# The experts' rows of seven token tiles summed by TensorE instead of VectorE at the end of a gated mixture-of-experts layer

## The chip, the cores and the metric

The kernel runs on one core of one Trainium2 chip. A core has TensorE (PE; its weight loads are shown apart as PEld), VectorE (DVE), ScalarE (ACT), GpSimd (POOL), SyncE (SP, here a queue of transfers), and 16 DMA engines between HBM and the on-chip memory SBUF. TensorE writes its results into PSUM, which has eight banks. The metric is the time of one execution on the device, in microseconds, as the median of several runs.

## The reference

Sixteen batches of 128 tokens with 256 features go through two gated residual steps. T = 2048 tokens in all, handled as 16 token tiles of 128.

```python
x = x + tanh(g_xattn[0]) * xattn(layernorm(x), ctx)          # 16 heads of 16, quantised q, k, v and attention
x = x + tanh(g_ffn[0]) * ffn(layernorm(x))

def ffn(hidden):                                             # E = 32 experts, K = 4 of them for each token
    scores = sqrt(softplus(flat @ router_w.T))
    _, idx = top_k(scores + expert_bias, 4)
    topv = take_along_axis(scores, idx); topv = topv / (topv.sum(-1) + 1e-20)
    out = sum over e of probs[:, e] * (silu(g_e) * u_e) @ down_e.T    # g_e, u_e clipped to +-7
    return out + the same with the shared expert
```

What matters here is the last sum: each token's result is x plus the shared expert's row plus four experts' rows, each times its own share (the tanh gate and the halving of silu are folded into the shares).

## The kernel before

The program has one instruction stream for each engine, written out by hand, with semaphores between them. `Queue.wait_ge` leaves out a wait that the same engine has already passed. There are three stages. In the first the keys and values are made. In the second (until about 880 us) attention runs over 256 pairs of token tile and head, with the routing of finished token tiles beside it; the normed rows of each token are scattered by POOL into `x_rows` in HBM, sorted by expert. In the third the experts run.

The third stage is a loop over 111 tiles of 128 rows: 16 shared tiles and 95 expert tiles (`TILES`). A tile is turned on PE (`turn_rows`, L675), copied by ACT (L1333), multiplied with the gate and up weights (`gate_up`, L703), clipped on DVE (L1157), given its tanh on ACT (L1338), multiplied on DVE (L1163, L1166), multiplied with the down weights (`down`, L711: an f32 product of 128x128 with 128x256, which the profile shows as two MATMUL records), and copied by ACT from the bank into `y_sb` (L1345), from where SP stores it to `y_rows` in HBM (L1692). The parts of a tile are staggered over six steps of the loop (`LAGS`). The bank of a down product is 6 or 2, turned rows are in banks 0 and 1, gate and up in 4 and 5, and bank 7 serves the tables. The weights of all experts are in SBUF (`W`, with 33 slots: the shared expert and 32 others); for tiles whose expert is known only at run time ACT first copies the gate and up weights aside (`hold_weights`, L1328).

Beside the loop POOL gathers the results back: 64 indirect transfers (L1616), one for each token tile t and choice k, each of 128 rows of 256 words, into 64 places in SBUF that are free by then (`yg`, `place_of`). `GATHERS` gives their order: token tiles 0 and 1 first, then by the number of finished expert tiles that each needs. Before each of them POOL waits until that many tiles have landed in HBM (`y_landed`, counted by SP). Each gather raises `yg_in` of its group of `add_order`.

DVE adds the rows to `x_sb` with one SCALAR_TENSOR_TENSOR for each (t, k): x_sb[t] = yg * share[t, k] + x_sb[t] (`add_rows`, L1181). The 8 additions of token tiles 0 and 1 (`SURE` = 2) stand inside the loop, and the other 56 behind it, in the groups of `add_order`: tiles 2 and 3, tiles 4 and 5, tiles 6 to 8, and then tiles 9 to 15 (`EARLY` = 9) for k = 0, for k = 1, for k = 2 and for k = 3. Each raises `row_added`; SP stores a token tile to `out` (L1704) when the addition of its last k is counted, in the order of t from 0 to 15.

Of the kernel before, what the change touches and what calls it, by code (L numbers as in the profile page):

```python
# [90 lines left out]
def build(nc, io):  # L91
# [12 lines left out]
    with ExitStack() as ctx:  # L104
# [217 lines left out]
        ADDED = [[0], [1], [2, 3], [4, 5], [6, 7, 8]]  # L322
        add_order = [[(t, k) for k in range(K) for t in tiles] for tiles in ADDED] + [[(t, k) for t in range(EARLY, NT)] for k in range(K)]
        add_group = {tk: n for n, group in enumerate(add_order) for tk in group}
        add_place = {tk: n for n, tk in enumerate(tk for group in add_order for tk in group)}

        def bank(k):
            return banks[:, k, :]
# [9 lines left out]
        rows_in, bias3_out = sem("rows_in"), sem("bias3_out")  # L338
        ctx_in = [sem(f"ctx_in{n}") for n in range(4)]
        ident_made, ones_made, iota_made, zero_made = sem("ident_made"), sem("ones_made"), sem("iota_made"), sem("zero_made")  # L340
        rows_zero, zero_st = sem("rows_zero"), sem("zero_st")
        gate_mm, gate_out = sem("gate_mm"), sem("gate_out")
        stats_out, var_eps, rstd_all_out = sem("stats_out"), sem("var_eps"), sem("rstd_all_out")
        item_mm, item_read, item_whole, item_full = sem("item_mm"), sem("item_read"), sem("item_whole"), sem("item_full")
# [2 lines left out]
        v_mm, v_out, v_max, v_scale, v_biased = sem("v_mm"), sem("v_out"), sem("v_max"), sem("v_scale"), sem("v_biased")  # L347
        v_rounded, v_turned, v_int_out = sem("v_rounded"), sem("v_turned"), sem("v_int_out")
        vsum_mm, vsum_read, vsum_done = sem("vsum_mm"), sem("vsum_read"), sem("vsum_done")
        wp_scaled, words_filled = sem("wp_scaled"), sem("words_filled")  # L350
        x_normed, x_turned, xqT_out, q_mm, q_copied = sem("x_normed"), sem("x_turned"), sem("xqT_out"), sem("q_mm"), sem("q_copied")
        q_scale, q_hi, q_cut = sem("q_scale"), sem("q_hi"), sem("q_cut")
        q_turned = [sem(f"q_turned{n}") for n in range(QR)]
# [26 lines left out]
        places_out, row_keys_out, pick_out, moved_out = sem("places_out"), sem("row_keys_out"), sem("pick_out"), sem("moved_out")  # L380
        y_landed, y_ready = sem("y_landed"), sem("y_ready")
        yg_in = [sem(f"yg_in{n}") for n in range(len(add_order))]
        row_added, out_st = sem("row_added"), sem("out_st")

        pe, dve, act, pool, sp = (Queue(e) for e in (nc.tensor, nc.vector, nc.scalar, nc.gpsimd, nc.sync))
        vstep, pstep = Steps(dve, dve_step), Steps(pool, pool_step)
# [271 lines left out]
        def tensor_experts(slot):  # L658
# [57 lines left out]
            for i in range(len(TILES) + LAGS - 1):  # L716
# [6 lines left out]
                else:  # L723
                    next(tables, None)

        def tensor_tables():
            s = Slots()
            pe.wait_ge(mask_out, len(GROUPS))
            pe.wait_ge(logit_out, NT)
            pe.wait_ge(keys_raw, len(GROUPS))  # L730
            for t in range(NT):
                ins = nc.tensor.matmul(post_bank[:, 0:E], ones_sq[:], mask[:, t, :], start=(t == 0), stop=(t == LAST))
            ins.then_inc(count_mm, 1)
            yield from s.upto(NAMED_AT)
# [197 lines left out]
        def vector_route(s, g):  # L932
# [33 lines left out]
            if own:  # L966
                dve.wait_ge(half_bits, g + 1)
                first_root(nc.vector, vstep, w_2)
                for _ in range(3):
                    vstep(nc.vector.tensor_tensor(w_4, w_2, w_2, ALU.mult))  # L970
                    vstep(nc.vector.scalar_tensor_tensor(out=w_4, in0=w_4, scalar=-0.5, in1=w_1, op0=ALU.mult, op1=ALU.mult))
                    vstep(nc.vector.scalar_tensor_tensor(out=w_2, in0=w_4, scalar=1.5, in1=w_2, op0=ALU.add, op1=ALU.mult))
                vstep(nc.vector.tensor_tensor(score_e[:, rows_of, :], w_2, w_1, ALU.mult))
                dve.wait_ge(gate_out, 2)
                dve.wait_ge(fillers, 5)
                nc.vector.tensor_tensor(choose[:, 0:n, 0:E], score_e[:, rows_of, :],
                                        bias_e[:].unsqueeze(1).broadcast_to([P, n, E]), ALU.add).then_inc(choose_out, 1)
            for i in range(n):
# [3 lines left out]
            ins.then_inc(top_out, 1)  # L982
            if own:
                dve.wait_ge(top_out, g + 1)
                dve.wait_ge(fillers, 5)
                nc.vector.tensor_copy(top4[:, 0:n, 0:K], top[:, 0:n, 0:K]).then_inc(top4_out, 1)
            for i in range(n):
                yield from s.upto(103 + i)
# [157 lines left out]
        def vector_experts(slot):  # L1146
# [41 lines left out]
            for i in range(len(TILES) + LAGS - 1):  # L1188
# [7 lines left out]
                    next(tables, None)  # L1196
                if i in sure_at:
                    add_rows(sure_at[i])
            for n in range(SURE, len(add_order)):
                add_rows(n)  # L1200

# [93 lines left out]
        def scalar_attention():  # L1295
            beside = Beside()
            beside.start(scalar_values())
            act.wait_ge(words_filled, 1)
            for i in range(U + LAG_V):
                a, v = i - LAG_X, i - LAG_V  # L1300
                if query_at(i) is not None:
                    beside.start(scalar_query(query_at(i)))
                for half in range(2):
                    if 0 <= a < U:
                        scalar_exp(a, half)
                    beside.slot()
                    if half == 0:
                        beside.slot()
                if v >= 0 and v % H == H - 1:
                    beside.start(scalar_after(v // H))  # L1310
                beside.slot()
            return beside.slot

        def scalar_experts(slot):
# [32 lines left out]
            for i in range(len(TILES) + LAGS - 1):  # L1347
# [3 lines left out]
                if i < ROUTE_STEPS:  # L1351
                    for _ in range(ROUTE_SLOTS):
                        slot()

        def gpsimd_constants():
# [21 lines left out]
        def gpsimd_late_constants():  # L1379
# [4 lines left out]
            nc.gpsimd.memset(minus_offset[:], -OFFSET).then_inc(zero_made, 1)  # L1384
            nc.gpsimd.iota(iota_i[:], pattern=[[REGION, E]], base=0, channel_multiplier=0).then_inc(iota_made, 1)
            nc.gpsimd.iota(lane_i[:], pattern=[[0, 1]], base=0, channel_multiplier=1).then_inc(iota_made, 1)
            nc.gpsimd.memset(zero_rows[:], 0.0).then_inc(rows_zero, 1)
            pool.wait_ge(iota_made, 2)
            nc.gpsimd.tensor_copy(region0[:], iota_i[:]).then_inc(iota_made, 1)
            nc.gpsimd.tensor_copy(lane[:], lane_i[:]).then_inc(iota_made, 1)  # L1390
# [2 lines left out]
            nc.gpsimd.tensor_scalar(key0[:], region0[:], -1.0, BIG, ALU.mult, ALU.add).then_inc(iota_made, 1)  # L1393
            nc.gpsimd.affine_select(out=before[:], in_=ones_sq[:], compare_op=ALU.is_gt, fill=0.0,
                                    base=0, pattern=[[1, P]], channel_multiplier=-1).then_inc(iota_made, 1)
            nc.gpsimd.memset(words[:, :, 0:WIDE * P], 0x6400).then_inc(words_filled, 1)
            nc.gpsimd.memset(choose[:], SENT).then_inc(fillers, 1)
            nc.gpsimd.memset(top4[:], SENT).then_inc(fillers, 1)

# [73 lines left out]
        def gpsimd_route(s, g):  # L1473
# [29 lines left out]
            if not own:  # L1503
                yield from s.upto(78)
                pool.wait_ge(half_bits, g + 1)
                first_root(nc.gpsimd, pstep, w_2)
                for _ in range(3):
                    for _ in newton(nc.gpsimd, pstep, w_1, w_2, w_4):
                        yield from s.upto(s.n + 1)
                pstep(nc.gpsimd.tensor_tensor(score_e[:, rows_of, :], w_2, w_1, ALU.mult))  # L1510
                yield from s.upto(86)
                pool.wait_ge(fillers, 5)
                pool.wait_ge(gate_out, 2)
                pool.wait_ge(chosen_out, g)
                nc.gpsimd.tensor_tensor(choose[:, 0:n, 0:E], score_e[:, rows_of, :],
                                        bias_e[:].unsqueeze(1).broadcast_to([P, n, E]), ALU.add).then_inc(choose_out, 1)
# [127 lines left out]

        def sync_zero_rows(n):

            sp.wait_ge(rows_zero, 1)
            nc.sync.dma_start(io["x_rows"].rearrange("(e r) d -> r e d", e=E)[0:P, 2 * n:2 * n + 2, :],
                              zero_rows[:].unsqueeze(1).broadcast_to([P, 2, D])).then_inc(zero_st, 16)

# [22 lines left out]
        def sync_experts(asked):  # L1673
# [26 lines left out]
                    if 0 <= i - lag < NTILE:  # L1700
                        part(i - lag)
            for t in range(NT):
                sp.wait_ge(row_added, add_place[t, K - 1] + 1)
                nc.sync.dma_start(io["out"].rearrange("(n p) d -> n p d", p=P)[t], x_sb[:, t, :]).then_inc(out_st, 16)  # L1704
            sp.wait_ge(out_st, 16 * NT)

# [70 lines left out]
```

## Time and profile before

| | us |
|---|---|
| median of 3 runs | 1114.2 |
| lowest and highest | 1113.41, 1119.46 |
| profiled execution, its own time | 1123.12 |
| its span in the trace | 1121.8 |
| TensorE's granted clock, mean over the span | 0.945 of full |

The profiled execution is one run, and its times below are counted in us from the start of its span. A row of the timeline gives the start, the length, the engine, the source line and the operation, what is written and read by the program's names, the count of instructions merged into the row, and in brackets the idle time before it with what ended it. The granted clock is 1.00 at 2.4 GHz and 0.50 at 1.2 GHz.

### The profile page before, as it was taken

How to read it: one execution, taken by the hardware profiler on the slowest of the kernel's cores; microseconds unless marked ns; L12 is line 12 of the kernel's file. 1: busy time of each engine (PE TensorE's matmuls, PEld its weight loads, DVE VectorE, ACT ScalarE, POOL GpSimd, SP SyncE). 2: the span in 40 equal slices, each digit the busy share in tenths (PEclk: the TensorE clock that was granted, in tenths of full speed). 3: DMA queues.
4: the chain of work that ended last, by engine and by line, in shares of the span. 5: the costliest groups of instructions: out<-in, count | busy, mean ns of one | idle time of the engine just before them, and what ended most of it. 6: DMA issues, size and time to landing. Idle time of an engine off the chain costs nothing.

```text
span 1121.8 us, 26574 instructions
## 1 busy us (share of the span) xinstructions
PE 934.6 (83%) x9056; PEld 551.7 (49%) x9056; DVE 945.8 (84%) x2077; ACT 798.2 (71%) x1506; POOL 640.2 (57%) x974
## 2 busy tenths in 40 slices
PE   5836999898998889989898889988897598989990
PEld 2412444444444444444444444444444486978880
DVE  5968899998999989988898989998897489765658
ACT  1326888897888869888897878889697133567870
POOL 4653445454554685677554776768758147044577
PEclk9959999999999989999999999999999699998995
DMA  5624998999988969998999969999889533557784
GB/s 189 115 54 81 155 188 147 185 196 176 197 151 168 170 127 162 181 197 161 177 171 157 169 121 161 167 174 172 133 146 176 203 103 112 158 162 214 207 242 133
DMA packets 501040, 181.24 MB, mean 162 GB/s; under 512 B 458279, under 2 KB 491303, under 8 KB 500906
## 3 DMA queue, kind: packets, MB, share of 16 engines
q1 hardware_dynamic: 493128, 160.36, 73.7%
q0 software_dynamic: 6144, 16.79, 5.5%
q10 hardware_dynamic: 1634, 2.39, 0.6%
q8 instruction: 73, 1.20, 0.5%
q14 instruction: 61, 0.50, 0.1%
HBM read 39.10 MB, written 27.13 MB: 59 GB/s over the span
## 4 chain that ended last, share of the span: by engine, by line
DVE 26%; PE 24%; POOL 12%; issue 12%; DMA 12%; ACT 10%; SPq 3%; ACTq 1%; POOLq 0%; DVEq 0%
DVE hmax L876 18%; PE banks L533 10%; DMA pT<-words 6%; ACT words L1272 6%; PE banks L703 3%; POOL pU L1450 3%; DMA xn<-y_rows,choose 2%; DMA y_rows<-pU 2%; POOL x_rows L1541 2%; PE banks L557 2%; PE banks L711 2%; PE banks L493 2%; PE banks L564 1%; PE banks L675 1%; DVE words L1166 1%
## 5 line engine op out<-in xcount | busy, mean ns | idle before, releaser
L1272 ACT ACTIVATE words<-banks,nbias,sq 128x1024 uint8<-128x1024 f32 x512 | 614.3, 1206 | 130.9 <-PE banks L533 111.7
L876 DVE TENSOR_REDUCE hmax<-banks 128x1 f32<-128x512 f32 x1024 | 645.1, 682 | 54.5 <-PE banks L533 51.6
L533 PE MATMUL banks<-arena,qT 128*128 128x512 bf16 x2048 | 550.7, 387 | 63.6 <-DVE hmax L876 48.2
L533 PEld LDWEIGHTS banks<-arena,qT 128*128 128x128 bf16 x2048 | 172.5, 98 | 299.6 <-DVE hmax L876 176.6
L1450 POOL CAST pU<-pT 128x1024 bf16<-128x1024 uint8 x256 | 264.3, 1040 | 59.1 <-PE banks L564 27.3
L557 PEld LDWEIGHTS banks<-arena,pT 128*128 128x128 f16 x2048 | 102.9, 96 | 107.7 <-ACT x2T L1286 19.2
L557 PE MATMUL banks<-arena,pT 128*128 128x16 bf16 x2048 | 116.1, 170 | 46.9 <-ACT x2T L1286 11.8
L1443 POOL TENSOR_TENSOR nb_t<-umax,sq 128x2 f32<-128x2 f32 x128 | 24.9, 195 | 216.1 <-DVE umax L881 215.4
L559 PE MATMUL banks<-v_corr,minus_offset 128*128 128x16 f16 x1024 | 101.2, 169 | 0.0
L1272 ACT ACTIVATION_READ_ACCUMULATOR words<-banks,nbias,sq 128x1 f32 x512 | 100.6, 197 | 0.0
L559 PEld LDWEIGHTS banks<-v_corr,minus_offset 128*128 128x128 f16 x1024 | 83.7, 97 | 20.0 <-issue 1.5
L703 PE MATMUL banks<-pT,arena 128*128 128x128 f32 x640 | 88.2, 282 | 5.0 <-DVE words L1157 4.9
L564 PE MATMUL banks<-arena,pU 128*128 128x16 bf16 x2048 | 88.3, 169 | 2.8 <-POOL pU L1450 2.8
L1157 DVE TENSOR_SCALAR words<-banks 128x256 f32<-128x256 f32 x111 | 47.0, 424 | 48.1 <-PE banks L703 45.9
L703 PEld LDWEIGHTS banks<-pT,arena 128*128 128x128 f32 x640 | 80.4, 197 | 6.9 <-DVE words L1157 6.2
L1541 POOL DMA_INDIRECT x_rows<-xn,pos_i x64 | 65.9, 1030 | 25.2 <-DVE pos_i L1011 12.8
L1338 ACT ACTIVATE words<-words 128x128 f32<-128x128 f32 x111 | 34.5, 311 | 61.3 <-DVE words L1157 61.3
L711 PE MATMUL banks<-arena,words 128*128 (+1 forms) x222 | 70.0, 400 | 7.8 <-DVE words L1166 5.0
L564 PEld LDWEIGHTS banks<-arena,pU 128*128 128x128 bf16 x2048 | 69.4, 96 | 3.1 <-POOL pU L1450 3.1
L1333 ACT COPY pT<-banks 128x256 f32<-128x256 f32 x111 | 40.8, 368 | 16.9 <-PE banks L675 16.9
L1166 DVE TENSOR_TENSOR words<-words 128x128 f32<-128x128 f32 x111 | 40.7, 367 | 3.8
L711 PEld LDWEIGHTS banks<-arena,words 128*128 128x128 f32 x222 | 34.7, 196 | 10.8 <-DVE words L1166 8.0
(301 smaller groups left out, 1040.3 us busy)
## 6 DMA issues: line engine op xcount, KB each, us to landing
arena<-in_experts SPq DMA_DIRECT2D x33, 384.0 KB, 4.7
pT<-x_rows SPq DMA_DIRECT2D x95, 128.0 KB
y_rows<-pU SPq DMA_DIRECT2D x95, 128.0 KB
pT<-words SPq DMA_TRANSPOSE x256, 4.0
x_rows<-zero_rows SPq DMA_DIRECT2D x16, 256.0 KB, 3.1
xn<-in_ctxT ACTq DMA_DIRECT2D x4, 512.0 KB, 7.3
out_y<-x_sb SPq DMA_DIRECT2D x16, 128.0 KB, 1.8
x_sb<-in_x SPq DMA_DIRECT2D x1, 1920.0 KB, 14.4
```

The lines of the kernel that those rows point to most:

```text
L533: return nc.tensor.matmul(out, qT[:, t % QR, h, :], kT[:, h // 2, k0:k0 + 512], start=True, stop=True)
L557: nc.tensor.matmul(bank(7)[:, cols], pT[:, u % NB, kt, :], v_int[:, kt, cols], start=(kt == 0), stop=False)
L559: nc.tensor.matmul(bank(7)[:, cols], minus_offset[:], v_corr[:, kt // 2, cols], start=False, stop=False)
L564: ins = nc.tensor.matmul(bank(7)[:, cols], pU[:, u % NU, c, two, :], v_int[:, WIDE + 2 * c + two, cols], start=False, stop=(c == PACKED - ...
L703: ins = nc.tensor.matmul(gate_up_bank(j)[:, half * P:(half + 1) * P], w, xgT[:, j % NXT, c, :], start=(c == 0), stop=(c == C - 1))
L711: nc.tensor.matmul(bank(6 if j % 2 == 0 else 2)[:, 0:D], hid[:, j % R, :], weights_of(j, 2 * C * I, FE), start=True, stop=True).then_inc(t ...
L876: nc.vector.tensor_reduce(hmax[:, u % MR, m:m + 1], bank(j % 3), AX.X, ALU.max).then_inc(max_out, 1)
L1157: nc.vector.tensor_scalar(gu[:, j % R, :], gate_up_bank(j)[:, 0:2 * I], 7.0, -7.0, ALU.min, ALU.max).then_inc(t_clip, 1)
L1166: nc.vector.tensor_tensor(hid[:, q, :], hid[:, q, :], gu[:, q, I:2 * I], ALU.mult).then_inc(t_hid, 1)
L1272: nc.scalar.activation(out, banks[:, b0:b0 + 2, :].rearrange("p m (n o) -> p (m n) o", o=1), ACT.Exp, bias=nbias[:, u % MR:u % MR + 1], sc ...
L1450: nc.gpsimd.tensor_copy(pU[:, u % NU], turned_bytes[:, u % NB]).then_inc(p_unpacked, 1)
L1541: nc.gpsimd.indirect_dma_start(out=io["x_rows"], out_offset=bass.IndirectOffsetOnAxis(ap=pos_i[:, t, k:k + 1].bitcast(U32), axis=0), in_=x ...
```

## The change

Token tiles 2 to 8 (`SUMMED`) are no longer added by DVE one row at a time. Behind the loop ACT makes, for each of their 28 pairs (t, k), a diagonal matrix: the identity `ident` times the column share[t, k], 128x128 in f32, written into `diagonals`, which lies over the slots 1 to 5 of `W`. PE multiplies each diagonal with the gathered rows, four products for a token tile summed in one bank (banks 0 to 6 for tiles 2 to 8). DVE then adds each bank to `x_sb` with one TENSOR_TENSOR, behind its additions of tiles 9 to 15 for k = 0 to 2 and ahead of those for k = 3. ACT starts when all down and gate products are done; PE starts when ACT's last copies are done, and waits for each diagonal and for each group of gathers.

SP's stores keep their order; `added_when` gives the new counts of `row_added`. Two semaphores are given up to make room for two new ones: `rows_zero` becomes the fifth count of `zero_made`, and `words_filled` the fourth of `fillers`, so that the two waits behind those count 6.

```diff
+        SUMMED = range(SURE, EARLY)
+        by_tensor = [(t, k) for t in SUMMED for k in range(K)]
+        by_vector = [tk for group in add_order for tk in group if tk[0] not in SUMMED]
+        add_place = {tk: n for n, tk in enumerate(by_vector)}
+
+        SUMS_AT = len(by_vector) - (NT - EARLY)
+        diagonals = W[:, 1:6, :].rearrange("p o f -> p (o f)")
+
+        def added_when(t):
+
+            if t in SUMMED:
+                return SUMS_AT + t - SURE + 1
+            return add_place[t, K - 1] + 1 + (len(SUMMED) if add_place[t, K - 1] >= SUMS_AT else 0)
...
@@ tensor_experts
+            pe.wait_ge(t_copy, len(TILES))
+            pe.wait_ge(t_clip, len(TILES))
+            pe.wait_ge(t_out, NTILE)
+            pe.wait_ge(need_out, 1)
+            for n, (t, k) in enumerate(by_tensor):
+                pe.wait_ge(diag_out, n + 1)
+                pe.wait_ge(yg_in[add_group[t, k]], 16 * len(add_order[add_group[t, k]]))
+                ins = nc.tensor.matmul(bank(t - SURE)[:, 0:D], diagonals[:, n * P:(n + 1) * P], yg[place_of[t, k]],
+                                       start=(k == 0), stop=(k == K - 1))
+                if k == K - 1:
+                    ins.then_inc(sum_mm, 1)
...
@@ vector_experts
-            for n in range(SURE, len(add_order)):
+            for n in range(len(ADDED), len(add_order) - 1):
                 add_rows(n)
+            for t in SUMMED:
+                dve.wait_ge(sum_mm, t - SURE + 1)
+                dve.wait_ge(t_shared, t + 1)
+                nc.vector.tensor_tensor(x_sb[:, t, :], x_sb[:, t, :], bank(t - SURE)[:, 0:D], ALU.add).then_inc(row_added, 1)
+            add_rows(len(add_order) - 1)
...
@@ scalar_experts
+            act.wait_ge(t_down, len(TILES))
+            act.wait_ge(t_gu, len(TILES))
+            act.wait_ge(share_out, 1)
+            for n, (t, k) in enumerate(by_tensor):
+                nc.scalar.activation(diagonals[:, n * P:(n + 1) * P], ident[:], ACT.Copy,
+                                     scale=share[:, t, k:k + 1]).then_inc(diag_out, 1)
...
@@ gpsimd_late_constants
-            nc.gpsimd.memset(zero_rows[:], 0.0).then_inc(rows_zero, 1)
+            nc.gpsimd.memset(zero_rows[:], 0.0).then_inc(zero_made, 1)
...
-            nc.gpsimd.memset(words[:, :, 0:WIDE * P], 0x6400).then_inc(words_filled, 1)
+            nc.gpsimd.memset(words[:, :, 0:WIDE * P], 0x6400).then_inc(fillers, 1)
...
@@ sync_experts
-                sp.wait_ge(row_added, add_place[t, K - 1] + 1)
+                sp.wait_ge(row_added, added_when(t))
```

## Rows read from the trace of the kernel before

**Rows 1.** The page: busy time, share of the span and instructions of each engine.

```profile
PE 934.6 (83%) x9056; PEld 551.7 (49%) x9056; DVE 945.8 (84%) x2077; ACT 798.2 (71%) x1506; POOL 640.2 (57%) x974
```

**Rows 2.** The timeline of the last 30 us, all engines.

```profile
1094.39 1.13 PE L711 MATMUL banks<-arena,words 128*128 x4 [0.45 <-ACT pU L1345]
1094.51 1.67 DVE L1181 SCALAR_TENSOR_TENSOR x_sb<-xn,share,x_sb 128x256 f32<-128x256 f32 x4
...
1096.30 0.68 ACT L1345 COPY pU<-banks 128x256 f32<-128x256 f32 x2 [1.89 <-DMA y_rows<-pU]
...
1097.75 1.22 POOL L1616 DMA_INDIRECT xn<-y_rows,choose  x1 [0.30 <-SPq L1696]
...
1099.28 15.53 POOL L1616 DMA_INDIRECT xn<-y_rows,choose  x1 [0.30 <-issue]
...
1112.71 1.27 DVE L1181 SCALAR_TENSOR_TENSOR x_sb<-xn,share,x_sb 128x256 f32<-128x256 f32 x3
...
1118.21 1.27 DVE L1181 SCALAR_TENSOR_TENSOR x_sb<-xn,share,x_sb 128x256 f32<-128x256 f32 x3
```

**Rows 3.** Line 1181: duration in ns (min/median/max), first and last start, form.

```profile
L1181 DVE SCALAR_TENSOR_TENSOR x_sb<-xn,share,x_sb x20: 476/480/485, 1009.3 to 1119.0; 128x256 f32<-128x256 f32 x20
```

**Rows 4.** Waits from 1094 to 1122: us in total, times, longest.

```profile
DVE x_sb L1181 <- DMA xn<-y_rows,choose: 2.6, 1, 2.6
ACT pU L1345 <- DMA y_rows<-pU: 1.9, 1, 1.9
```

**Rows 5.** Busy time by stretch: PE, PEld, DVE, ACT, POOL, clock, DMA, GB/s.

```profile
1100.00:1105.00 5.00, 0.00 (x0) 0.00 (x0) 5.00 (x14) 0.00 (x0) 5.00 (x1) 0.50 0.53 178
```

**Rows 6.** Line 1616: ns on POOL for ten gathers; landing of all.

```profile
L1616 POOL DMA_INDIRECT pT<-y_rows,choose x10: 942/946/953, 1043.5 to 1082.3; - x10
...
DMA to landing us min/median/max: 3.2/3.9/17.3
```

**Rows 7.** Lines 891, 1338 and 1345: duration in ns (min/median/max).

```profile
L891 DVE TENSOR_TENSOR xn<-banks,norm x16: 414/416/425, 154.2 to 874.5; 128x256 f32<-128x256 f32 x16
...
L1338 ACT ACTIVATE words<-words x111: 309/311/330, 890.3 to 1093.6; 128x128 f32<-128x128 f32 x111
...
L1345 ACT COPY pU<-banks x95: 352/362/381, 929.0 to 1096.6; 128x256 f32<-128x256 f32 x95
```

**Rows 8.** Groups by line, whole kernel: busy us, mean ns, idle before.

```profile
L1226 ACT ACT_TABLE_LOAD x1 | 1.3, 1283 | 5.1 <-issue 5.1
```

**Rows 9.** Timeline of PE, two places: one product, and two in a row.

```profile
990.76 0.60 PE L711 MATMUL banks<-arena,words 128*128 x2
...
1092.91 1.03 PE L711 MATMUL banks<-arena,words 128*128 x4
```

**Rows 10.** PE by stretch: length, busy (instructions), granted clock, DMA share, GB/s.

```profile
390.00:391.00 1.00, 0.00 (x0) 1.00 0.13 7
391.00:392.00 1.00, 0.11 (x1) 0.96 1.03 228
392.00:393.00 1.00, 1.00 (x3) 0.50 1.27 289
...
395.00:396.00 1.00, 1.00 (x6) 0.83 1.12 207
```

**Rows 11.** The same view around 1010.

```profile
1007.00:1008.00 1.00, 0.57 (x4) 1.00 0.95 313
...
1009.00:1010.00 1.00, 0.00 (x0) 0.87 0.83 263
...
1016.00:1017.00 1.00, 1.00 (x7) 0.72 0.92 204
```

**Rows 12.** The chain that ended last, from 1010: start, us, what.

```profile
1010.65 2.08 PE banks L703 x8
1012.73 0.85 PE banks L711 x2
```

More of the change, by code:

```diff
@@ L324, in build @@
         add_group = {tk: n for n, group in enumerate(add_order) for tk in group}
-        add_place = {tk: n for n, tk in enumerate(tk for group in add_order for tk in group)}
+        SUMMED = range(SURE, EARLY)
[8 more added lines that the diff above has]
+            return add_place[t, K - 1] + 1 + (len(SUMMED) if add_place[t, K - 1] >= SUMS_AT else 0)
         def bank(k):
@@ L340, in build @@
         ident_made, ones_made, iota_made, zero_made = sem("ident_made"), sem("ones_made"), sem("iota_made"), sem("zero_made")
-        rows_zero, zero_st = sem("rows_zero"), sem("zero_st")
+        zero_st = sem("zero_st")
         gate_mm, gate_out = sem("gate_mm"), sem("gate_out")
@@ L349, in build @@
         vsum_mm, vsum_read, vsum_done = sem("vsum_mm"), sem("vsum_read"), sem("vsum_done")
-        wp_scaled, words_filled = sem("wp_scaled"), sem("words_filled")
+        wp_scaled = sem("wp_scaled")
         x_normed, x_turned, xqT_out, q_mm, q_copied = sem("x_normed"), sem("x_turned"), sem("xqT_out"), sem("q_mm"), sem("q_copied")
@@ L382, in build @@
         yg_in = [sem(f"yg_in{n}") for n in range(len(add_order))]
-        row_added, out_st = sem("row_added"), sem("out_st")
+        row_added, diag_out, sum_mm, out_st = sem("row_added"), sem("diag_out"), sem("sum_mm"), sem("out_st")
         pe, dve, act, pool, sp = (Queue(e) for e in (nc.tensor, nc.vector, nc.scalar, nc.gpsimd, nc.sync))
@@ L974, in vector_route @@
                 dve.wait_ge(gate_out, 2)
-                dve.wait_ge(fillers, 5)
+                dve.wait_ge(fillers, 6)
                 nc.vector.tensor_tensor(choose[:, 0:n, 0:E], score_e[:, rows_of, :],
@@ L984, in vector_route @@
                 dve.wait_ge(top_out, g + 1)
-                dve.wait_ge(fillers, 5)
+                dve.wait_ge(fillers, 6)
                 nc.vector.tensor_copy(top4[:, 0:n, 0:K], top[:, 0:n, 0:K]).then_inc(top4_out, 1)
@@ L1297, in scalar_attention @@
             beside.start(scalar_values())
-            act.wait_ge(words_filled, 1)
+            act.wait_ge(fillers, 4)
             for i in range(U + LAG_V):
@@ L1511, in gpsimd_route @@
                 yield from s.upto(86)
-                pool.wait_ge(fillers, 5)
+                pool.wait_ge(fillers, 6)
                 pool.wait_ge(gate_out, 2)
@@ L1645, in sync_zero_rows @@
         def sync_zero_rows(n):
-            sp.wait_ge(rows_zero, 1)
+            sp.wait_ge(zero_made, 5)
             nc.sync.dma_start(io["x_rows"].rearrange("(e r) d -> r e d", e=E)[0:P, 2 * n:2 * n + 2, :],
```

## The prediction

> **What bounds the kernel now.** I read the page first: PE and DVE are busy 83 and 84% of the span [rows 1], and nothing but the last 30 us is edited (the other edits only let two marks share a counter with marks of the same engine). So the question is the end, and the share of busy time says nothing about it. I took the timeline of the end next. The tile loop is over on DVE at 1094.5, on PE at 1095.5 and on ACT at 1097.0 [rows 2]. From 1094.51 DVE runs one kind of work only, the additions of L1181, 56 of them (4 rows for each of the 14 token tiles 2 to 15): 49 up to 1113.98, a wait, and 7 more to 1119.48 [rows 2, 3]. Each takes 0.480 us [rows 3]; four take 1.67, so one starts (1.67 - 0.48) / 3 = 0.396 us after the other. 56 x 0.396 + 0.08 = 22.3 us, and the stretch is 24.97 us long: the 2.64 us left over is the one wait, for the last of the gathers [rows 4]. PE and ACT do nothing after 1097 [rows 5]. So DVE sets the end, with one transfer. The last store issues after the last addition; from that addition's end to the end of the span are 1121.84 - 1119.48 = 2.36 us.
>
> The wait has a cause of its own. The last gather is on POOL for 15.53 us where the others take 0.95 to 1.2; it ends at 1114.81, 0.83 us after DVE's additions stop at 1113.98, and its rows land 17.3 us after its start, 3.9 being the median [rows 2, 6]. POOL was held until DVE stopped. The Trainium skill has a rule for this (SBUF - State Buffer, Who interferes with whom): a VectorE instruction with two inputs in SBUF contends with a GpSimd instruction that reads SBUF, and the one that comes later is blocked. The one held gather agrees; the three before it, issued beside the same additions, went by in 0.95 to 1.22 us and do not [rows 2, 6].
>
> **The change part by part.** Removed from DVE: 28 of the 56 additions, 28 x 0.396 = 11.1 us. Added to it: 7 sums of a PSUM bank into x_sb; the nearest row is a TENSOR_TENSOR of 128x256 from PSUM at 0.416 us [rows 7]. DVE's new order is 21 additions (tiles 9 to 15, k 0 to 2), 1094.51 to 1094.51 + 20 x 0.396 + 0.48 = 1102.9; then the 7 sums; then the 7 additions of k = 3.
>
> ACT: 28 products of ident with a column of share, 128x128. The nearest row is the 128x128 ACTIVATE, 0.311 us [rows 7]; were they as long as the 128x256 COPY, 0.362 [rows 7], they would still come faster than PE takes them. They stand behind ACT's last copy, which ends at 1096.98 (1096.30 + 0.68) after a wait of 1.89 us for a store [rows 2, 4]. Only the first is on the path: first diagonal at about 1097.3. No table load: the only one of the kernel is at its start, and ACTIVATEs go on through the loop without another; one more would be 1.28 us [rows 8], which I keep for the upper end.
>
> PE: 28 f32 products of 128x128 with 128x256. The same shape is L711, two records for each product: one product takes 0.60 us, two take 1.03 [rows 9], so one more is 0.43 us. 28 take 0.60 + 27 x 0.43 = 12.2 us at the full clock. The waits: for ACT's last copy (the banks it read are written again), for the diagonals, and for gathers of tiles 2 to 8, which landed long before 1097. Started at 1097.35, after one semaphore, the last product ends at 1109.6. The first sums are ready before DVE asks (tile 2 at 1099.3), the fifth and later are waited for, each 1.7 us behind the other; so DVE waits for PE, not PE for DVE. After the last product: one sum, 0.07 + 0.42, then 7 additions, 6 x 0.396 + 0.48 = 2.86, then 2.36: 1109.6 + 0.5 + 2.9 + 2.3 = 1115.2 against 1121.8. That is 6.6 us less at the full clock.
>
> SP: the stores keep their order and their number; those of tiles 2 to 8 now follow the sums (1103 to 1110, 1.7 us apart), the last seven the last additions as before. Nothing stands behind them. POOL: the same gathers. The last one may be held again, but now only by 21 additions that end at 1102.9; with 0.83 us to its end and 1.8 more to landing (1116.6 - 1114.8) its rows are there by 1105.5, 4 us before they are asked for. If an earlier one is held as well, that of tile 15, k = 2, DVE itself stops after 14 additions (1100.1), waits to 1102.8, and is through at 1105.6: still ahead of PE. So the 2.64 us wait goes with the change, as part of the 6.6.
>
> **The clock.** PE is idle from 1095.52 to 1097.35, 1.8 us, and starts afresh. After 1.9 us of idleness between dense work the granted clock fell at 391.96, and came back at about 395.3, 3.4 us later, with PE at work [rows 10]. After 3.1 us of idleness (1007.57 to 1010.65) it was at half (1.2 GHz) from 1009.74 to 1016.6, with PE idle for the first of that [rows 11, 12]. In the half-rate stretch one product of this shape took 0.85 us, twice 0.43 [rows 12]. So I expect one dip of 3.4 us inside the stream, in which half of the work is lost: 1.7 us. That leaves 6.6 - 1.7 = 4.9 us.
>
> This sum is made against the profiled execution's own 1123.12 us (span 1121.8, 1.3 us around it): 1118.2. The timed runs have a median of 1114.2, 8.9 us lower; the end of the kernel is taken to be alike in both, so 1114.2 - 4.9 = 1109.3.
>
> **Rivals.**
> (1) The clock stays at full. For it: the gap is the shortest of those after which it fell. Gain 6.6, time 1107.6.
> (2) The last gather was held in the profiled execution only; the timed runs of before hold no 2.64 us wait. For it: only one gather of four was held. Against it: what holds it, DVE's unbroken additions, is in every run. (By the Trainium skill's rule above it would be held in every run too, and the gain stay 4.9.) Gain 4.9 - 2.6 = 2.3 with the dip, 4.0 without; time 1110.2 to 1111.9.
> (3) Slower: the clock falls and stays at half for the whole stream. 28 x 0.85 = 23.8 us, last product at 1097.35 + 0.2 + 23.8 = 1121.4, end at 1127.1, 5.3 us later than now: 1119.5. It decides from 13.2 us at half rate (13.2 / 2 = 6.6). Against it: both stretches of half rate shown ended under steady work, after 3.4 and after 6.8 us in all [rows 10, 11].
> (4) The change gives nothing: PE's stream is slowed by its waits, two on each product. It would need 12.2 + 6.6 = 18.8 us, 0.67 a product. In the loop the products have waits between them and keep 0.43. Half of such a loss would give 1112.6.
>
> **How the numbers follow.** A measurement of this kernel tells about 0.5%, 5.6 us, from no change. Chances: the forecast 0.42, (1) 0.18, (2) 0.25, (3) 0.05, (4) 0.06, other 0.04. Faster by over 5.6 us: nearly all of (1) and about a third of the forecast, whose dip may be cut short and whose median moves by 1 us either way: 0.33. Slower by over 5.6: most of (3) and some of the other: 0.06. Within: 0.61. The range: down to (1) less 1.5 us for the spread, 1106; up to (2) with a second dip or a table load, 1113.7. It leaves out (3) and part of (4).
>
> **What the profile of the changed kernel would show.** DVE free at about 1103 counted from a loop end at 1094.5; sums 1.7 us apart, 3.4 where the clock is down, each waiting for PE; diagonals 0.2 to 0.3 us apart, far ahead of PE; 28 products in 12.2 us, or 13.9 with one dip; the last gather released by 1104; 7 additions without a wait behind the sum of tile 8. From DVE's loop end to the end of the span 22.4 us (20.7 without a dip), where before has 27.3. It is wrong if the diagonals come slower than 0.43 us apart, if PE's products do not follow each other without gaps, or if the last copy of ACT comes later.

## The result, and the profile after

Timed in nine rounds beside the kernel before on the same chips, the changed kernel has a median of 1113.4 us (1109.2 to 1115.2), the kernel before 1119.5 (1113.4 to 1124.2). The ratio is 0.9949, 95% interval 0.9927 to 0.9972: 5.7 us faster, 3.1 to 8.2. The median of before given at the start, 1114.2, was that of three runs and lay low in its own spread; ratios, not medians, are compared below. The change was timed again in another set of rounds (r_after): 0.9931, 0.9902 to 0.9961. So it is faster by some 0.6%.

The profiled execution took 1115.14 us, its span is 1113.9. For comparing ends I count from the end of DVE's last product of the loop (its 111th L1166 in before, L1191 here) to the end of the span. That product is in before, and in the changed kernel:

```profile
1094.30 0.29 DVE L1166 TENSOR_TENSOR words<-words 128x128 f32<-128x128 f32 x1
```

```profile
1091.57 0.29 DVE L1191 TENSOR_TENSOR words<-words 128x128 f32<-128x128 f32 x1
```

So the end takes 1121.84 - 1094.59 = 27.25 us before, and 1113.86 - 1091.86 = 22.0 after. This length of the end is used throughout. The timeline of the changed kernel's end (columns as in [rows 2]; rows chosen):

```profile
1091.67 1.13 PE L724 MATMUL banks<-arena,words 128*128 x4 [0.46 <-ACT pU L1375]
1091.78 1.66 DVE L1206 SCALAR_TENSOR_TENSOR x_sb<-pT,share,x_sb 128x256 f32<-128x256 f32 x4
...
1093.17 0.37 ACT L1375 COPY pU<-banks 128x256 f32<-128x256 f32 x1 [0.17 <-DMA y_rows<-pU]
1093.44 8.29 ACT L1389 ACTIVATE arena<-ident,share 128x128 f32<-128x128 f32 x28
1094.10 1.86 PE L746 MATMUL banks<-xn,arena 128*128 128x256 f32 x4 [1.30 <-ACT arena L1389]
1095.75 1.06 PE L746 MATMUL banks<-more_room,arena 128*128 128x256 f32 x2
1096.60 1.06 PE L746 MATMUL banks<-arena 128*128 128x256 f32 x2
...
1097.73 3.26 POOL L1653 DMA_INDIRECT xn<-y_rows,choose  x1 [0.30 <-issue]
...
1098.91 1.26 DVE L1206 SCALAR_TENSOR_TENSOR x_sb<-xn,share,x_sb 128x256 f32<-128x256 f32 x3
1100.10 0.74 DVE L1229 TENSOR_TENSOR x_sb<-x_sb,banks 128x256 f32<-128x256 f32 x2
1101.24 0.42 DVE L1229 TENSOR_TENSOR x_sb<-x_sb,banks 128x256 f32<-128x256 f32 x1 [0.41 <-PE banks L746]
...
1106.65 1.46 PE L746 MATMUL banks<-qT,arena 128*128 128x256 f32 x6
...
1108.15 0.42 DVE L1229 TENSOR_TENSOR x_sb<-x_sb,banks 128x256 f32<-128x256 f32 x1 [1.31 <-PE banks L746]
...
1110.07 1.27 DVE L1206 SCALAR_TENSOR_TENSOR x_sb<-xn,share,x_sb 128x256 f32<-128x256 f32 x3
```

DVE starts its 21 additions at 1091.78 and is through at 1100.17; then come the sums, the later ones each after a wait of 1.3 us for PE, 1.73 us apart; and 7 additions end at 1111.34, with no wait before them. Where DVE waited 2.64 us for a gather [rows 4] it now waits 5.6 us in five pieces for PE:

```profile
DVE x_sb L1229 <- PE banks L746: 5.6, 5, 1.3
ACT pU L1375 <- DMA y_rows<-pU: 2.1, 3, 1.0
```

The chain that ended last says the same: from 1094.10 it is PE's stream of 56 records, and behind it DVE's last seven additions.

```profile
1094.10 14.03 PE banks L746 x56
...
1108.48 2.85 DVE x_sb L1206 x7
```

The stream took 14.03 us and not 12.2, since the clock fell inside it (PE by stretch, columns as in [rows 10]): 0.65 in the stretch from 1094 and 0.64 in that from 1097 put the half rate between 1094.3 and 1097.7, 3.4 us. There one product took 0.85 us (1095.75 to 1096.60).

```profile
1093.00:1094.00 1.00, 0.00 (x0) 1.00 0.77 246
1094.00:1095.00 1.00, 0.90 (x3) 0.65 0.70 177
1095.00:1096.00 1.00, 1.00 (x4) 0.50 0.84 274
...
1097.00:1098.00 1.00, 1.00 (x4) 0.64 0.69 232
```

The rest of the difference of the two spans, 2.7 us, lies ahead of the loop's end (1094.59 against 1091.86). The place of that end varies by more than this between profiles of one kernel: 1084.0 to 1091.9 in four of the changed one.

### The profile page after: what moved, and what is told of

It reads as the page before. It is cut to its first block, busy times and chain, and to the rows that moved or that the text cites. A ratio compares the mean times of both kernels' runs of the same rounds, so it can differ in the third digit from the quotient of the medians.

```text
span 1113.9 us, 26567 instructions
## 1 busy us (share of the span) xinstructions
PE 934.8 (84%) x8984; PEld 558.8 (50%) x9112; DVE 931.0 (84%) x2056; ACT 806.9 (72%) x1534; POOL 629.7 (57%) x974
## 4 chain that ended last, share of the span: by engine, by line
PE 27%; DVE 27%; DMA 12%; POOL 12%; issue 10%; ACT 9%; SPq 1%; ACTq 0%; POOLq 0%; DVEq 0%
DVE hmax L901 18%; DMA pT<-words 9%; PE banks L546 8%; ACT words L1302 7%; PE banks L716 5%; POOL pU L1487 3%; PE banks L724 2%; PE banks L570 2%; POOL x_rows L1578 2%; PE banks L506 1%; PE banks L688 1%; PE banks L577 1%; PE banks L746 1%; DMA y_rows<-pU 1%; PE banks L471 1%
## 5 line engine op out<-in xcount | busy, mean ns | idle before, releaser
L546 PE MATMUL banks<-arena,qT 128*128 128x512 bf16 x1920 | 513.9, 386 | 74.2 <-DVE hmax L901 50.1
L1191 DVE TENSOR_TENSOR words<-words 128x128 f32<-128x128 f32 x111 | 40.8, 367 | 3.8
L688 PE MATMUL banks<-ident,pT 128*128 128x128 f32 x190 | 37.3, 278 | 3.3 <-ACT pT L1363 2.1
```

What stands on the lines that cost most here:

```text
L546: return nc.tensor.matmul(out, qT[:, t % QR, h, :], kT[:, h // 2, k0:k0 + 512], start=True, stop=True)
L688: ins = nc.tensor.transpose(bank(j % 2)[:, c * P:(c + 1) * P], rows[:, c * P:(c + 1) * P], ident[:])
```

## The experiments

Sixteen runs followed, some of them repeats of one kernel. "End" is the length defined above; before has 27.25, the change 22.0.

**Does anything but the end gain?** The marks alone (e1_marks): `rows_zero` and `words_filled` given up as in the change, the rest as before.

```diff
-            nc.gpsimd.memset(zero_rows[:], 0.0).then_inc(rows_zero, 1)
+            nc.gpsimd.memset(zero_rows[:], 0.0).then_inc(zero_made, 1)
...
-            sp.wait_ge(rows_zero, 1)
+            sp.wait_ge(zero_made, 5)
```

> The kernel before with only the two semaphores given up (the zeroed rows counted in zero_made, the filled words in fillers). Theory (the end alone gains): within 0.2% of before, and 27.2 us from DVE's last product of the loop to the end of the span, 24.6 if the last gather happens not to be held. Rival (part of the gain comes from these edits, as the timed medians differ by 6.0 us and the ends of the two profiles by 5.25): 0.5 to 1 us faster than before, with the same end.

Measured: ratio 0.9994 (0.9969 to 1.0018), end 28.46 us. The marks give nothing that the timing tells; its interval, 2.7 us to one side and 3.5 to the other, can't exclude the rival's 0.5 to 1 us. The end is even longer than before, though no work of it was touched. POOL's last two gathers, and DVE's wait, in that kernel:

```profile
1091.46 16.32 POOL L1616 DMA_INDIRECT xn<-y_rows,choose  x1 [0.30 <-issue]
1108.09 0.95 POOL L1616 DMA_INDIRECT xn<-y_rows,choose  x1 [0.30 <-issue]
```

```profile
DVE x_sb L1181 <- DMA xn<-y_rows,choose: 3.8, 1, 3.8
```

This time the last gather but one was held until DVE's additions stopped, and the last came behind it: the wait is 3.8 us instead of 2.6. The kernel before, profiled again (r_before), beside a repeat of the changed one:

> The kernel before, unchanged, for a second profile of its end and as the measure of what the timing tells (ratio 1.000 within 0.25%). Theory (a held gather is the rule in this order, one or two of them): a wait of 2.6 or 3.8 us for the last gather, and 27.2 to 28.5 us from DVE's loop end to the end. Rival (the hold is a chance): no wait, 24.6 us.

> The changed kernel, unchanged, for a second profile. Theory: from DVE's loop end to the end are 20.3 us without a dip of the clock in PE's stream, 22.0 with one, and up to 0.8 more if ACT's last copies come as late as in the profile of before (2.4 us behind DVE instead of 1.7). The timed median 5.2 to 6.5 us below before. Rival (the gain is the 4.9 us forecast): 0.3 to 0.6 us less.

Measured: r_before 0.9991 (0.9961 to 1.0020), which is what the timing makes of the same kernel; its last gather took 16.32 us from 1094.13, the wait was 2.6 us, end 27.17. r_after: 0.9931, end 20.28 us. So in all four profiles of this order of additions (before, r_before, e1_marks, and e10_beside below) a gather was held, at a cost of 2.6 us of DVE's time in three and 3.8 in one. The rival that the hold was a chance of one execution falls.

**What holds POOL?** One more DVE operation behind the 28 additions of tiles 2 to 8 (e2_gap1), reading a PSUM bank and one tile of SBUF; then five of them, one behind each group (e5_gaps).

```diff
                 add_rows(n)
+                if n == len(ADDED) - 1:
+                    nc.vector.tensor_tensor(w1[:].rearrange("p n e -> p (n e)")[:, 0:P], post_bank[:, 0:P], ident[:], ALU.add)
```

> The kernel before with one more DVE operation behind the 28 additions of tiles 2 to 8: a 128x128 sum of a PSUM bank and ident, into a tile that nobody reads. Theory (POOL is held by DVE operations with two inputs in SBUF, and any moment with another kind of operation lets it through): the last gather ends within about 1 us of that operation (about 11.5 us behind the end of the loop instead of 20), no wait for it, and the end comes 2.64 - 0.3 = 2.3 us earlier, 24.9 us from loop to end. Rival A (POOL needs DVE idle, of whatever kind the operation is): the gather ends 0.8 us behind the 49th addition as before, and the end is 0.3 us later, 27.5 us. Rival B (the hold is a chance of the one profile): the gather takes 0.95 us from its start, 24.9 us too, but its end stands at no relation to the new operation.

> The kernel before with five DVE operations of one SBUF input (128x128 sums of a PSUM bank and ident into tiles that nobody reads), one behind each group of additions up to that of k = 1: 0.2 us each, 1.0 in all. In the run with one such operation the gather that was held ended 0.9 us behind its start, and the next one, issued then, was held in its turn until DVE stopped. Theory (each such operation lets one gather through): both late gathers are through by the third of the five, DVE has no wait before the last seven additions, and from DVE's loop end to the end are 22.3 + 1.0 + 2.4 = 25.7 us, against 27.25 to 28.5 in the profiles of this order (before, marks, one operation); the timed median 1.5 to 2.8 us below before. Rival (the held gather is one of the last two whatever DVE does, for another reason): a wait of 2.6 us or more is still there, 28 us or more.

The timeline of e2_gap1, POOL and DVE:

```profile
1093.37 8.01 POOL L1618 DMA_INDIRECT xn<-y_rows,choose  x1 [0.30 <-SPq L1698]
1101.68 8.21 POOL L1618 DMA_INDIRECT xn<-y_rows,choose  x1 [0.31 <-issue]
```

```profile
1100.48 0.28 DVE L1202 TENSOR_TENSOR w<-banks,ident 128x128 f32<-128x128 f32 x1
```

and of e5_gaps:

```profile
1098.82 0.28 DVE L1203 TENSOR_TENSOR w<-banks,ident 128x128 f32<-128x128 f32 x1
```

```profile
1096.25 1.08 POOL L1619 DMA_INDIRECT xn<-y_rows,choose  x1 [0.30 <-SPq L1699]
1097.64 2.07 POOL L1619 DMA_INDIRECT xn<-y_rows,choose  x1 [0.30 <-issue]
```

In e2_gap1 the held gather ends at 1101.38, 0.90 us behind the start of the added operation, though DVE had additions again from 1100.68. The next gather was issued at 1101.68, beside those, and was held in its turn to 1109.89, 0.83 us behind the 49th addition. End 27.47 us, ratio 0.9989 (0.9963 to 1.0015): one opening let one gather through, and won nothing since the next was caught, which neither theory had foreseen. In e5_gaps the held one ends at 1099.71, 0.89 us behind the start of the second opening; DVE has no wait for a gather, and the end is 25.48 us for the 25.7 expected. Timed, 0.9977 (0.9952 to 1.0003), 2.6 us, as expected but not told from nothing. So it is shown that a held gather waits for a break in DVE's unbroken SCALAR_TENSOR_TENSORs, which have two tensor inputs in SBUF, and that one TENSOR_TENSOR with one of its inputs in PSUM makes such a break. Which property of that operation does it isn't separated: it differs from the additions in its inputs, its kind and its length at once. The additions end 0.07 us behind its start, and counted from there the gather ends 0.83 us later, as it does where DVE stops altogether. The Trainium skill (SBUF - State Buffer, Who interferes with whom) has the rule for the inputs: two in SBUF contend with a GpSimd instruction that reads SBUF. The hold agrees with it, with an exception that no run explains: beside the same additions some gathers go by, at 0.94 to 1.28 us each, before one is caught.

**What can taking the additions away give?** The 28 additions of tiles 2 to 8 left out (e8_left_out), so that their experts' rows are missing in the output.

```diff
-            for n in range(SURE, len(add_order)):
+            for n in range(len(ADDED), len(add_order)):
                 add_rows(n)
...
```

The stores of tiles 2 to 8 then wait for the shared expert's row alone.

> The kernel before with the 28 additions of tiles 2 to 8 left out, so that their experts' rows are missing from the output; gathers and stores all stay. It gives the most that taking these additions from DVE can bring. Theory: 21 additions take 8.4 us, in which one or both of the last gathers are held; they land 11 to 14 us behind the loop end, and then come 2.9 + 2.4: 16.3 to 19.5 us from loop end to end, so that of 11.1 us taken from DVE only 8 to 10.5 come back even with nothing put in their place. Rival (no holding at so short a stretch): the last gather lands by 9.5 us, 14.7 us in all.

Measured: end 14.24 us. The theory missed, and the rival was right: the last gather went by in 1.28 us, and DVE's 28 additions ran without a wait.

```profile
1097.02 1.28 POOL L1616 DMA_INDIRECT xn<-y_rows,choose  x1 [0.30 <-issue]
```

```profile
1102.54 1.26 DVE L1181 SCALAR_TENSOR_TENSOR x_sb<-xn,share,x_sb 128x256 f32<-128x256 f32 x3
```

So 13.0 us were to be had by the end's length: 11.1 of additions and 2.6 of the wait, less 0.8 that came back in the stores (from the last addition to the end 3.16 us, 1103.80 to 1106.96, for 2.36 before). The change takes 5.25 to 6.9 of them. By the timing it is 10.8 us (ratio 0.9904, 0.9870 to 0.9938: 6.9 to 14.6 us), whose interval holds the 13.

**Do the diagonals and products cost anything themselves?** Made as in the change but not read, with DVE's 56 additions as before (e10_beside).

```diff
-            for n in range(len(ADDED), len(add_order) - 1):
+            for n in range(SURE, len(add_order)):
                 add_rows(n)
-            for t in SUMMED:
-                dve.wait_ge(sum_mm, t - SURE + 1)
...
```

> The changed kernel's diagonals and products made but not read, with all 56 additions on DVE as before. Theory (ACT's and PE's new work lies beside DVE's and costs nothing itself): the end as in before, 27.2 to 28.5 us from the loop end, additions 0.396 us apart; diagonals and products done within 16 us of the loop end. Rival (reading the same rows and writing into W disturbs DVE or the gathers): additions over 0.41 us apart, or over 29 us.

Measured: 1.0013 (0.9984 to 1.0041), end 27.18 us; the additions keep their pace, the last gather is held as before.

```profile
1090.26 15.53 POOL L1646 DMA_INDIRECT xn<-y_rows,choose  x1 [0.30 <-issue]
```

```profile
1087.36 8.29 ACT L1382 ACTIVATE arena<-ident,share 128x128 f32<-128x128 f32 x28
```

So the end shows no cost of the new work while DVE sets it, and its length counts once DVE waits for it.

**The dip of the clock.** Three products of warming in PE's gap (e3_warm), into a bank that nobody reads.

```diff
+            pe.wait_ge(need_out, 1)
+            for _ in range(3):
+                nc.tensor.matmul(post_bank[:, 0:D], ident[:], W[:, 6, 0:D], start=True, stop=True)
             pe.wait_ge(t_copy, len(TILES))
             pe.wait_ge(t_clip, len(TILES))
             pe.wait_ge(t_out, NTILE)
-            pe.wait_ge(need_out, 1)
```

> The changed kernel with three products of 128x128 with 128x256 on PE, into the unused bank 7, between the end of its loop and its wait for ACT's last copies (1.3 us of work in a gap of 1.3 to 1.8). Theory (the dip of the clock inside the stream comes of PE's idleness before it and costs 1.6 us): the granted clock stays at 1.00 through the stream, 28 products take 12.3 us instead of 14.0, and the end comes 1.7 us earlier, 20.3 us from DVE's loop end. Rival (the clock falls for what PE did earlier in the last tiles of the loop, or at a fixed moment): a dip is still there, and the end is the same 22.0 or up to 0.4 later.

Measured: 0.9943 (0.9916 to 0.9969), end 20.23 us; PE's first and last rows:

```profile
1092.87 1.46 PE L741 MATMUL banks<-arena,ident 128*128 128x256 f32 x6
1094.26 1.10 PE L748 MATMUL banks<-xn,arena 128*128 128x256 f32 x4
...
1105.13 1.46 PE L748 MATMUL banks<-qT,arena 128*128 128x256 f32 x6
```

28 products in 1106.59 - 1094.26 = 12.33 us, and the clock at 1.00 throughout. That looked like a proof of the theory, but r_after, with the gap and without warming, does the same:

```profile
1091.32 1.10 PE L746 MATMUL banks<-xn,arena 128*128 128x256 f32 x4 [1.33 <-ACT arena L1389]
...
1102.19 1.46 PE L746 MATMUL banks<-qT,arena 128*128 128x256 f32 x6
```

```profile
1090.00:1091.00 1.00, 0.00 (x0) 1.00 0.97 304
1091.00:1092.00 1.00, 0.68 (x3) 1.00 0.81 257
1092.00:1093.00 1.00, 1.00 (x6) 1.00 0.61 169
```

12.33 us again, after 1.33 us of idleness, with the clock at full. So two more profiles of the changed kernel, with no rounds:

> The changed kernel, unchanged, a third profile. Theory (PE's 1.3 to 2 us of idleness ahead of its stream lets the clock fall in part of the executions, as the first and not the second profile of this kernel showed): either no dip and 20.3 us from DVE's loop end to the end, or a dip of 3.4 us and 22.0. Rival (the dip came of something else in the first profile): other lengths than these two.

> The changed kernel, unchanged, a fourth profile; as the third: 20.3 us without a dip, 22.0 with one.

Ends 20.37 and 20.52 us, gaps of 1.45 and 1.61 us, no dip. Over all profiles with the gap (the four of the change, and e4, e9, e10, e12 here), the dip came in 2 of 8, after 1.30 us (the first profile) and 1.53 us (e10_beside), and not after 1.97 us (e9_cold). In the four with warming (e3, e6, e7, e11) it never came. So the length of the gap alone does not decide it. A dip costs 22.0 - 20.3 = 1.7 us.

The gap that the prediction took its dip from can be asked the same way. PE's idleness of 1.92 us at 390 [rows 10] comes in all 18 profiles at the same place of the program, 1.92 to 1.94 us long, between 385 and 394. The clock fell within 1.4 us of its end in 11 of them, and not in the other 7. The changed kernel's first profile is one of the 7 (columns as in [rows 10]):

```profile
390.00:391.00 1.00, 0.35 (x2) 1.00 1.98 37
391.00:392.00 1.00, 0.00 (x0) 1.00 0.58 127
392.00:393.00 1.00, 0.51 (x2) 1.00 1.28 287
393.00:394.00 1.00, 1.00 (x22) 1.00 1.10 217
```

That warming prevents the dip fits, but is not shown: four without one would come by chance about once in three times at 2 in 8.

**Is what stands behind the last product the next thing to move?** DVE's order changed (e4_sums_last): 21 additions, the sums of tiles 2 to 4, the additions of k = 3, then the sums of tiles 5 to 8, the stores in the order of completion. The order is a list:

```diff
+        PLAN = [('add', 5), ('add', 6), ('add', 7), ('sum', 2), ('sum', 3), ('sum', 4), ('add', 8), ('sum', 5), ('sum', 6), ('sum', 7), ('sum', 8)]
...
-            for t in range(NT):
+            for t in sorted(range(NT), key=added_when):
                 sp.wait_ge(row_added, added_when(t))
```

> The changed kernel with another order on DVE: 21 additions, the sums of tiles 2 to 4, the 7 additions of k = 3, then the sums of tiles 5 to 8, and the stores in that order. Theory (PE's stream sets the end, and everything behind its last product is added to it): the 7 additions go into DVE's waits for PE, and the end comes 2.85 us less one pitch earlier, about 19.3 us from the loop end; the last gather, let go when DVE's 21 additions end, lands about 11 us behind the loop's end and its additions wait 1 to 2 us for it without cost. Rival (the seven stores at the end are limited by SP or the DMA queue, not by the additions): less than 1 us gained.

Measured: 0.9916 (0.9889 to 0.9943), end 20.62 us, more than the 19.3 expected. The timeline of DVE shows why, with POOL's beside it:

```profile
1098.37 1.07 DVE L1229 TENSOR_TENSOR x_sb<-x_sb,banks 128x256 f32<-128x256 f32 x3
1103.55 0.48 DVE L1205 SCALAR_TENSOR_TENSOR x_sb<-x2T,share,x_sb 128x256 f32<-128x256 f32 x1 [4.11 <-DMA xn<-y_rows,choose]
...
1106.33 1.40 DVE L1229 TENSOR_TENSOR x_sb<-x_sb,banks 128x256 f32<-128x256 f32 x4
```

```profile
1094.03 5.24 POOL L1650 DMA_INDIRECT xn<-y_rows,choose  x1 [0.30 <-issue]
1099.58 0.95 POOL L1650 DMA_INDIRECT xn<-y_rows,choose  x1 [0.30 <-issue]
```

The 21 additions held the last gather but one until the first sum (it ends 0.90 us behind that sum's start), the last came behind it, and now DVE was early enough to wait 4.11 us for it. The last sum ended 2.8 us behind PE's last product (1104.90) instead of 0.4, and the stores behind it took 3.0 us. The held gather costs nothing in the change because DVE waits for PE anyway; whoever shortens PE's part meets it. The remedy follows: the sums, which let a held gather go, set between the additions.

**The version with that remedy.** e6_six (six tiles on PE, tile 2 back on DVE) and e7_seven (seven), both with warming; then e7_seven again, and without warming twice.

```diff
+        PLAN = [(slice(None, None), 5), (slice(0, 4), 6), ('sum', 2), (slice(4, None), 6), ('sum', 3), (slice(0, 4), 7), ('sum', 4), (slice(4, None), 7), ('sum', 5), (slice(None, None), 8), ('sum', 6), ('sum', 7), ('sum', 8)]
```

Here `(slice(0, 4), 6)` stands for the first four additions of group 6 (k = 1), and `('sum', 2)` for the sum of tile 2.

> The changed kernel with tiles 3 to 8 summed by TensorE and tile 2 added by DVE with the late ones, the sums set between DVE's additions, each where PE should have it ready (11, 15, 20, 24, 32 additions), the last two behind all additions, and three products of warming on PE. Leaves nothing out. Theory (the end is the longer of DVE's work, 32 x 0.396 + 6 x 0.33 = 14.7 us, and PE's stream, 2.2 + 10.4 + 0.4 = 13.0 us, and the held gathers are let through by the sums between): 17.0 to 17.5 us from DVE's loop end to the end, 4.5 to 5 us less than the change. Rival (the late gathers are held in spite of the sums between): a wait of 1 to 4 us before the additions of k = 3, 18.5 to 21 us.

> The changed kernel with its seven tiles on TensorE as they are, the sums set between DVE's additions and the last three behind all of them, and three products of warming on PE. Theory: PE's stream sets the end, 2.2 + 12.2 = 14.4 us behind the loop end, plus 0.4 for the last sum and 2.3 for the store: 17.1 us; 1.7 more if the clock dips. Rival (held gathers): the additions of k = 3 wait, 18.5 to 21 us.

> The kernel with seven sums set between the additions and the last three behind them, without the three products of warming. Theory (PE's 1.3 to 1.8 us of idleness ahead of the stream lets the clock fall in some executions): 16.9 us from loop end to end where it does not fall, 18.6 where it does, and a timed median 0.5 to 1.5 us above the one with warming. Rival (the fall is rare, or does not come from this gap): the median is the same.

> The seven sums set between the additions with three products of warming, again, beside the same without warming. Theory: no dip, 16.9 us from DVE's loop end to the end, timed 10 to 11 us below before (ratio 0.990 to 0.991). Rival (the ratio of 0.9874 of its five runs before was right and something besides the end gains): 0.988 or less.

> The same without warming, again. Theory: 17.0 to 17.7 us without a dip, 18.6 to 19.4 with one; if two of five executions dip, the mean is 0.7 us above that with warming, which the timing does not tell (its bounds are 3 us wide): a ratio of 0.991. Rival (the dip costs more in the timed runs than in the profiles): over 1.5 us above it.

| | ratio to before (95%) | end, us |
|---|---|---|
| e6_six | 0.9911 (0.9884 to 0.9939) | 17.52 |
| e7_seven | 0.9874 (0.9836 to 0.9912) | 16.87 |
| e11_seven_again | 0.9908 (0.9874 to 0.9941) | 17.03 |
| e9_cold | 0.9916 (0.9887 to 0.9945) | 17.66 |
| e12_cold_again | 0.9904 (0.9866 to 0.9941) | 17.21 |

The ends came within 0.25 us of what was expected, but for e9_cold (17.66 for 16.9), where ACT's last copy ended 2.35 us behind DVE. In e7_seven no addition waits for a gather, and the end is PE's last product, one sum and a store:

```profile
1108.74 0.76 DVE L1231 TENSOR_TENSOR x_sb<-x_sb,banks 128x256 f32<-128x256 f32 x2
1110.81 0.42 DVE L1231 TENSOR_TENSOR x_sb<-x_sb,banks 128x256 f32<-128x256 f32 x1 [1.30 <-PE banks L747]
```

This is about 1% below before (0.9908, side by side with 0.9904 without warming). Its end is 2.6 to 3.7 us shorter than that of the change without a dip, as every profile of both shows. That it beats the change in the timing rests on all the runs together: the five ratios of the table lie below the three of the change and of e3_warm (0.9949, 0.9931, 0.9943), while in the one set of rounds that had both, 0.9916 (e9_cold) and 0.9931 (r_after) aren't told apart. Warming is worth nothing that the timing tells. e7_seven's 0.9874 did not come again and is taken for spread.

## Why the prediction was right or wrong

**What bounds the kernel: right.** The end got shorter in each of the four profiles of the change, by 5.25 to 7.0 us; neither the marks (0.9994) nor the new work beside DVE's (1.0013) moved the time by anything that the timing tells, some 3 us.

**The parts: right, each near its row.** 21 additions took 8.39 us (1091.78 to 1100.17) for 8.4; a sum 0.42 for 0.416; diagonals came 0.30 us apart ((8.29 - 0.31) / 27), ahead of PE; 28 products took 12.33 us at the full clock for 12.2; the last seven additions 2.86 for 2.86; the store 2.5 for 2.36. From DVE's loop end to the end, 20.7 us were forecast without a dip and 20.3 to 20.5 measured in three profiles, 22.4 with one and 22.0 measured in one. The gap ahead of PE's stream was 1.3 to 1.6 us in the change for the 1.8 of before's profile, since ACT's last copy ended 1.7 to 2.0 us behind DVE, not 2.4. Two readings were off without weight: DVE waited for PE from the fourth sum on, with the dip from the third, not from the fifth (by the prediction's own figures tile 5's was ready at 1104.5 and asked for at 1103.9), and no sums came 3.4 us apart, since the one dip was over before DVE asked for the first. From [rows 10] the fall reads 391.92, not 391.96.

**The held gather: right.** It was in before's other profiles too, sometimes two of them at 3.8 us instead of 2.64, and it cost the change nothing: released at 1100.99, it was asked for at 1108.5. Rival (2), 2.3 to 4.0 us, falls.

**The clock: the step that failed.** "So I expect one dip of 3.4 us inside the stream, in which half of the work is lost: 1.7 us." The size was right where it happened, 1.7 us. What failed is that I took it as certain: it came in 1 of 4 profiles of the change, and in 2 of the 8 with such a gap. The gap of 1.9 us at 390 [rows 10] was one execution, and after that same gap the clock fell in 11 profiles of 18. At 2 in 8 the term is 0.4 us, and the gain at the end about 6.9 - 0.4 = 6.5 us; with the 3.8 us waits of some executions of before a little more. Rival (1), 6.6 us, is what three of the four profiles show, and it had 0.18. The two timed ratios say 5.7 (3.1 to 8.2) and 7.7 us (4.4 to 11.0).

**The chances: wrong.** With 4.9 us I called no change by 0.5% the likeliest (0.61) and faster 0.33; it is faster by 0.51% and 0.69%, both intervals clear of no change. The dip's 1.7 us moved 6.6 us, over the line of 5.6, to 4.9, under it. The line itself was too high: the nine rounds bound the gain to 2.6 us either way, so that even 4.9 us would have been told from no change. That is the second term that failed, "A measurement of this kernel tells about 0.5%", where 0.23% was measured. The timing alone can't tell a gain of 6.5 us from one of 4.9, its interval holds both; that the dip was counted too high is shown by the profiles. The time forecast, 1109.3, was 4.1 us below the measured 1113.4 while the gain was too small: that is the base, the median of three runs, 1114.2, where sets of 9 to 34 runs have medians of 1118.1 to 1120.5. That 1113.4 lies inside the range of 1106 to 1113.7 is luck: the upper bound was set for rival (2), which did not occur.

**Rivals (3) and (4)** did not occur: no stretch of half rate outlasted 3.4 us, and the waits did not slow PE's products (0.432 us apart).

## What to carry to other kernels

Work moved off the engine that sets the end gives back only down to the next length in line, so work out each: here 13 us lay in DVE's queue, PE's 12.3 us stream and what stood behind it left half of them, and setting the sums between the additions brought about 3 us more. A GpSimd gather beside an unbroken run of SCALAR_TENSOR_TENSORs with both tensors in SBUF may be late by the rest of that run; here a TENSOR_TENSOR that reads PSUM, set between them, let it through. Price a clock dip after a short gap by the share of profiles in which it comes at that place, and take several: one profile shows each gap once, and the same gap was followed by a fall in some executions and not in others. And take the line between change and no change from the interval that the timing will give, not from the spread of single runs.

## What the runs showed of the hardware that was not expected

A held gather ended 0.82 to 0.83 us behind the end of the last SCALAR_TENSOR_TENSOR before a break, whatever made the break. In six cases DVE stopped (before, r_before, e1_marks, e10_beside, and the second one in e2_gap1) or paused: in the fourth profile of the change (r_after3) two additions from 1089.06 took 1.02 us instead of 0.87, and the gather held since 1087.90 ended at 1090.36, 0.82 us behind the end of the first. Whether that pause let the gather go or came with it isn't known. In nine cases the break was a TENSOR_TENSOR with one input in PSUM, and the gather ended 0.89 to 0.90 us behind its start, since it starts 0.07 us before the addition ahead of it ends: e2_gap1, e5_gaps, e4_sums_last, e3_warm, twice in e6_six, and the other three profiles of the change.

In e2_gap1 one break served one gather, and the next was held again, for 8.21 us. Which gather is caught is open: the second that was issued beside the additions in r_after, the third in e2_gap1, the fourth in e5_gaps, and in e8_left_out none of four.

The granted clock stayed at full after 1.97 us of idleness and fell after 1.30 us; after one gap of 1.92 us, at the same place of the program, it fell in 11 of 18 profiles. So the gap's length alone does not tell.
